# Autocorrelation: six VectorE products of 512 columns as three of 1024, with the sums in another order

### What is the reference?

```python
qf = jnp.fft.fft(q, axis=2)
kf = jnp.fft.fft(k, axis=2)
corr = jnp.fft.ifft(qf * jnp.conj(kf), axis=2).real
topk = int(C * np.log(L))                      # 9
w, idx = jax.lax.top_k(corr.transpose(0, 1, 3, 2), topk)
w = jax.nn.softmax(w, axis=-1)
pos = jnp.arange(L)[:, None]
out = jnp.zeros_like(v)
for i in range(topk):
    g = jnp.minimum(idx[:, :, None, :, i] + pos, L - 1)
    out = out + w[:, :, None, :, i] * jnp.take_along_axis(v, g, axis=2)
```

### Which lines change?

The two products of the query become one operation of 2 x 512 columns, with q's transform broadcast over the two context transforms. The four shift products become two: both transforms of the weights (two PSUM banks side by side) times vc broadcast, then times vs broadcast. The slots of `shift` so hold wc·vc, ws·vc, wc·vs, ws·vs. GpSimd pairs slots 0 and 3, and 2 and 1, and waits for both operations ahead of the first sum.

```diff
@@ gpsimd @@
-                for n, (one, other, op) in enumerate(((0, 1, ALU.add), (3, 2, ALU.subtract))):
-                    pool.wait_ge(S["shift_ready"], 2 * b + n + 1)
+                pool.wait_ge(S["shift_ready"], 2 * b + 2)
+                for n, (one, other, op) in enumerate(((0, 3, ALU.add), (2, 1, ALU.subtract))):
                     nc.gpsimd.tensor_tensor(sums[:, n, :], shift[:, one, :], shift[:, other, :], op)\
                       .then_inc(S["sums_ready"], 1)
@@ vector: multiply @@
-                tt(prod[:, 0, :], ps[:, Q_BANK, :], freq[:, b % 2, K1, :], ALU.mult)
-                tt(prod[:, 1, :], ps[:, Q_BANK, :], freq[:, b % 2, K2, :], ALU.mult).then_inc(S["prod_ready"], 1)
+                tt(prod[:, :, :], ps[:, Q_BANK, :].unsqueeze(1).to_broadcast([P, 2, D]), freq[:, b % 2, K1:K2 + 1, :],
+                   ALU.mult).then_inc(S["prod_ready"], 1)
@@ vector: multiply_shift @@
-                wc, ws = ps[:, W_BANK, :], ps[:, W_BANK + 1, :]
-                vc, vs = freq[:, b % 2, VC, :], freq[:, b % 2, VS, :]
-                tt(shift[:, 0, :], wc, vc, ALU.mult)
-                tt(shift[:, 1, :], ws, vs, ALU.mult).then_inc(S["shift_ready"], 1)
-                tt(shift[:, 2, :], ws, vc, ALU.mult)
-                tt(shift[:, 3, :], wc, vs, ALU.mult).then_inc(S["shift_ready"], 1)
+                for n, kind in enumerate((VC, VS)):
+                    tt(shift[:, 2 * n:2 * n + 2, :], ps[:, W_BANK:W_BANK + 2, :],
+                       freq[:, b % 2, kind, :].unsqueeze(1).to_broadcast([P, 2, D]), ALU.mult)\
+                      .then_inc(S["shift_ready"], 1)
```

### What did one profiled run look like?

How to read it: one execution, slowest core, us unless ns; L and a number is a source line. 1 busy time by engine, 2 the same in 40 slices (tenths; PEclk the granted TensorE clock), 3 DMA queues, 4 the chain that set the end, 5 groups by cost and what they waited for, 6 DMA issues and landing times. The chain is left out here.

```text
span 1279.3 us, 17406 instructions
## 1 busy us (share of the span) xinstructions
PE 1177.8 (92%) x5816; PEld 853.5 (67%) x5816; DVE 896.2 (70%) x1561; ACT 418.0 (33%) x1122; POOL 493.2 (39%) x463
## 2 busy tenths in 40 slices
PE   5999698899999999999999999869999889988886
PEld 4876645677877777777778777756788645544553
DVE  5688556776777776777676777755663679848997
ACT  4341202222322233322233232344333054411554
POOL 3282524644344434434434433223120204354552
PEclk9999799999999999999999999979999999989999
DMA  6000601101101010110110100202110120000001
GB/s 240 1 1 10 227 20 33 50 26 30 38 26 33 25 41 25 27 38 25 33 33 25 33 25 14 99 1 91 72 66 1 52 76 1 1 0 1 1 2 66
DMA packets 23770, 51.34 MB, mean 40 GB/s; under 512 B 4322, under 2 KB 5347, under 8 KB 22307
## 3 DMA queue, kind: packets, MB, share of 16 engines
q1 hardware_dynamic: 23714, 50.63, 12.1%
HBM read 48.52 MB, written 2.10 MB: 40 GB/s over the span
## 5 line engine op out<-in xcount | busy, mean ns | idle before, releaser
L911 POOL TENSOR_TENSOR a_qT<-a_turned 128x512 f32<-128x512 f32 x64 | 81.6, 1275 | 270.9 <-DVE a_turned L1156 270.9
L1085 ACT ACTIVATE a_prob<-ps,a_bias 128x128 f32<-128x128 f32 x256 | 90.7, 366 | 172.1 <-DVE a_bias L1185 172.1
L45 PE MATMUL ps<-a_xT,a_wq 128*128 128x512 f32 x320 | 138.0, 431 | 4.5 <-issue 4.3
L45 PE MATMUL ps<-a_wo,a_oT 128*128 (+1 forms) x256 | 113.4, 443 | 15.1 <-DVE a_oT L57 14.9
L47 PE MATMUL ps<-a_xT,a_wq 128*128 128x512 f32 x320 | 126.6, 396 | 0.0
L46 PE MATMUL ps<-a_xT,a_wq 128*128 128x512 f32 x320 | 126.2, 394 | 0.0
L1178 DVE COPY_PREDICATED ps<-a_mask,a_fill 128x512 f32<-128x512 int32 x64 | 72.2, 1127 | 67.1 <-issue 66.5
L128 POOL TENSOR_SCALAR varpe<-meanvar 128x1 f32<-128x1 f32 x64 | 31.4, 491 | 193.2 <-DVE meanvar L123 193.2
L47 PE MATMUL ps<-a_wo,a_oT 128*128 (+1 forms) x256 | 103.0, 402 | 0.0
L46 PE MATMUL ps<-a_wo,a_oT 128*128 (+1 forms) x256 | 101.7, 397 | 0.0
L1017 PEld LDWEIGHTS ps<-a_kT,a_qT 128*128 128x128 f32 x512 | 66.6, 193 | 42.6 <-issue 39.5
(11 more groups left out here) (328 smaller groups left out, 2786.0 us busy)
## 6 DMA issues: line engine op xcount, KB each, us to landing
a_piece<-in_a_wq SPq DMA_DIRECT2D x32, 256.0 KB, 2.6
a_piece<-in_a_wo SPq DMA_DIRECT2D x32, 256.0 KB, 3.0
ctxT<-in_ctxT SPq DMA_DIRECT2D x5, 1024.0 KB, 7.4
ctxT<-in_f_w SPq DMA_DIRECT2D x4, 1024.0 KB, 6.8
x<-in_x SPq DMA_DIRECT2D x8, 256.0 KB, 8.6
f_w<-in_f_w SPq DMA_DIRECT2D x2, 1024.0 KB, 6.9
a_wk<-in_a_wk SPq DMA_DIRECT2D x8, 256.0 KB, 2.6
a_wv<-in_a_wv SPq DMA_DIRECT2D x1, 2048.0 KB, 12.1
```

Of the source, the lines that this page charges most:

```text
L45: nc.tensor.matmul(out, weights[HI], moving[HI], start=first, stop=False)
L911: nc.gpsimd.tensor_tensor(dst, turned[:, slot, 0, :], turned[:, slot, 1, :], ALU.add)\
L1085: nc.scalar.activation(prob[:, slot, h, :], ps[:, S_BANK, h * P:(h + 1) * P], ACT.Exp, bias=bias[:, slot, h:h + 1], scale=scale, accum_out ...
```

### How fast was the old version?

| | before |
|---|---|
| time, median of 3 | 1280.83 us |
| profiled execution | 1281.14 us, span 1279.3 us |
| busy: TensorE | 1177.8 us (92%) |
| busy: VectorE | 896.2 us (70%) |
| busy: GpSimd | 493.2 us (39%) |
| busy: ScalarE | 418.0 us (33%) |
| chain that ended last, GpSimd sums (L1666) | 2% of the span |
| chain, output matmuls (L1722) | 1% of the span |

### Faster or slower?

Slower: a run takes 0.66% more time than it did.

The changed kernel takes 1289.38 us, the median of five runs (1286.56 to 1294.77), against 1280.83 us before. The ratio is 1.0066, with a 95% interval of 1.0042 to 1.0090: slower. The five runs differ by 8.2 us among themselves, and their spans go with TensorE's mean granted clock: 1284.8 us at 0.972, 1287.3 at 0.969, 1287.6 at 0.968, 1291.0 at 0.966 and 1293.0 at 0.963. The profile that follows is of the slowest of them (span 1293.0 us); that of before had 1279.3 us at 0.972.

A forecast was written before the change was run, and what follows sets the result against it. The prediction took a loop of waits through four engines to bound the autocorrelation. Sums 1.08 us later in each of eight blocks add 8.6 us to 1280.83, giving 1289.4 us, range 1286.0 to 1292.0.

The forecast's parts named there:

- a loop through four engines: Autocorrelation: waits through VectorE products, GpSimd sums, TensorE output matmuls and next block's transposes and correlation bind it, 12.70 us per block.
- the merges save VectorE little: VectorE products: merging saves about 0.06 us for each merged pair, 0.18 us a block.
- the query's part of it lies off the path: Merged products: the 0.18 us a block saved shortens VectorE's stretch behind the sums, which does not end the wait.
- the sums start 1.08 us later in each turn: GpSimd's sums: need both wide products, so start 2.52 us after the first product begins instead of 1.44, 1.08 us later.
- everything behind the sums moves by as much: Output matmuls and everything behind them on TensorE: move by the sums' 1.08 us; eight blocks give 8.6 us.
- the sums might run faster where they now lie: GpSimd's sums: if they run faster at their later place, the loss shrinks to some 5 us; no separate chance given.
- a way to no loss: ScalarE's weights release TensorE, delay falls into slack, only 0.18 us a block counts: 1279.4 us; within 0.2% given 0.04.

### Why was the prediction right in its time, and in which step it was off?

The main cause of the longer time is the later start of GpSimd's sums. Each sum takes one product of the cosine half and one of the sine half; four narrow products could deliver the first pair after 1.44 us, while the two wide ones, grouped by the other factor, deliver nothing complete before both have ended, 2.50 us. With the products left narrow and only the wait for all four added, the kernel took 1291.69 us (1.0075 times before); with the products just as wide but grouped so that the first one holds a complete pair, it took 1279.58 us (0.9982). The later start accounts for 5 to 6 us of the 8.5 us by which the median rose; the rest goes with TensorE's granted clock.

- That a loop through four engines (VectorE, GpSimd, TensorE, ScalarE) bounds this layer, with GpSimd's sums on it in every turn, held: a change of the sums' start changed every middle turn.
- That the merges save VectorE little held. It was put at 0.06 us for each merged pair; the shift's two merges saved 0.13 us a turn. That the query's part of it lies off the path held too: with the query's two products merged and nothing else changed, a turn still took 12.70 us.
- That the sums start 1.08 us later in each turn held: 1.06 us was measured.
- The step that failed is that everything behind the sums moves by as much, 8 x 1.08 = 8.6 us. A turn grew by 0.70 us (12.70 to 13.40). Two pieces of the chain gave 0.35 us back. The pair of sums shrank from 2.96 to 2.82 us, as they now lie otherwise against one VectorE instruction that slows them (last section; that this is the reason is argued from its times). That the sums might run faster where they now lie was a side case of the prediction. And TensorE's transposes of the weights shrank from 0.65 to 0.44 us: before, TensorE could not load the weights ahead of time, as ScalarE had them ready only 0.06 us before the output matmuls ended; now they are ready 1.3 us before. The prediction had named a way to no loss: ScalarE's weights, and not the sums, release TensorE, and the delay falls into slack. The weights did come as late as the sums, but the slack gave back 0.21 us and not 1.08.
- What the delay costs by itself is thus 5 to 6 us, not 8.6. The profiles show 4.3 us over the first six turns, about 1.0 us more ahead of the first sums (28.40 us from the first DMA issue of the chain's run ahead of them, against 27.39), and about 1 us in the last turn (11.07 us against 9.97 with the wait alone moved). The runs say a little less. At a mean granted clock of 0.972, 0.969, 0.968 and 0.966 the changed kernel had spans of 1284.8, 1287.3, 1287.6 and 1291.0 us, and the runs of the kernel before at these clocks had medians of 1279.0, 1281.6, 1283.0 and 1285.7: 4.6 to 5.8 us less.
- What brought the median to the predicted time, some 3 us more, was not in the sum at all. The spans rise as the granted clock falls, in the kernel before too, and the five runs of the changed kernel have a median clock of 0.968 against 0.971. In the slowest of them the last turn took 13.25 us instead of 9.97, at a clock of 0.61 instead of 0.83, after TensorE had idled 3.44 us instead of 2.07. With matmuls repeated in that idle time the last turn took 9.63 us at a clock of 1.00, and the kernel 1286.53 us. So of these two executions, the one in which TensorE idled less kept the higher clock. How much of the 3 us the longer waits cause stays open: with only the wait moved, TensorE idled 3.57 us at this place and the last turn took 11.07 us, at 0.85; and with only the query's products merged and no turn longer, the runs had a median clock of 0.968 too, and 1284.10 us.

So the direction was right, and so was the mechanism up to the start of the sums. The time of 1289.4 us was met because a delay overrated by about 3 us and a lower clock that the prediction did not have, of about the same worth, cancelled: that is luck.

### What carries over to other kernels?

Merging two instructions saves a fixed part (here about 0.07 us for each pair), and can make a consumer that needed only the first results wait for the last (here the first sum, by 1.06 us). So group the merged work by what the consumer needs: pair the operands such that each wide instruction completes something, and the merge costs nothing (12.64 us a turn, where it took 12.70 unmerged and 13.40 in the other grouping). And when a delay is added to a loop, look at each join behind it for the input that was nearly as late: that slack is the part of the delay that is not paid.

### What did the runs show of the hardware that was not expected?

GpSimd's sums and one VectorE instruction slow each other. Timelines of one turn of the kernel before, first GpSimd's, then VectorE's:

```profile
1068.42 1.28 POOL L1666 TENSOR_TENSOR a_sums<-a_shift 128x512 f32<-128x512 f32 x1 [9.76 <-DVE a_shift L1812]
```

```profile
1069.65 1.72 POOL L1666 TENSOR_TENSOR a_sums<-a_shift 128x512 f32<-128x512 f32 x1
```

```profile
1069.38 0.86 DVE L1842 SCALAR_TENSOR_TENSOR a_picked<-a_less,a_exp 128x512 f32<-128x512 f32 x1
```

The first sum ran beside products that read PSUM and SBUF and took 1.28 us. The second ran beside L1842, which reads two operands from SBUF, and took 1.72; L1842 itself took 0.86 us. In the changed kernel the same instruction (L1840 there) starts 0.23 us ahead of the sums and takes 0.68 us. There the first sum is the slower one:

```profile
1075.04 1.58 POOL L1666 TENSOR_TENSOR a_sums<-a_shift 128x512 f32<-128x512 f32 x1 [10.60 <-DVE a_shift L1810]
```

```profile
1076.58 1.27 POOL L1666 TENSOR_TENSOR a_sums<-a_shift 128x512 f32<-128x512 f32 x1
```

So it is not the kind of sum (the first adds, the second subtracts) but what runs beside it, and the pair as a whole is 0.14 us shorter. The Trainium skill says in SBUF — State Buffer, section "Who interferes with whom", that a VectorE instruction with two SBUF inputs contends with a GpSimd instruction that reads SBUF, and that one with at most one SBUF input, outside the modes that use two ports, does not. The trace agrees, with 1.72 and 1.28 us.

In the kernel whose wide products each complete a pair, the one that read its two PSUM banks in reverse order took 1214 ns, and the forward one 1224 ns: the reversed order costs nothing.
